# First product of batches 4 to 15 in three float32r passes over 12-bit parts, without Strassen, in blocks of 512 tokens

### Which function is being tuned?

```python
def cond(v, q, W3, b3, W2, b2):          # v: (16, 256, 512), q: (16, 256)
    q_emb = relu(q @ W3 + b3)            # (16, 512)
    v_sum = sum(v, axis=1, keepdims=True)
    x = (256 * v + v_sum) * q_emb[:, None, :]
    return relu(x @ W2 + b2)             # the first product

def ffn(h, weight, rram):                # weight, rram: (512, 512)
    h_q = where(h > 0.33, 0.5, where(h < -0.33, -0.5, 0))
    w_q = where(weight > 0.2, 0.6, where(weight < -0.2, -0.6, 0))
    return einsum('bsd,od->bso', h_q, w_q + rram)   # the second product

out = x + ffn(cond(x, cond_1024, W3, b3, W2, b2), weight, rram)   # float32
```

### What was edited?

Batches 4 to 15 no longer go through Strassen in the first product. w2 and each scaled batch are cut by a bit mask into an upper part of 12 bits and a rest (`hi`, `lo`), and a third operand is formed from both (`df`); each product of 512 tokens is then three float32r passes: hi by hi and lo by lo into a bank, the bank multiplied in place by ScalarE, and df by df on top. The second product has no Strassen either; it goes tile by tile against `wT_lo` and `wT_hi`. The work goes in blocks of two batches (512 tokens), and a block's passes alternate with the projection of the block before. The residual tiles have 12 slots, loads and stores are reordered to fit, and the weight is quantized on VectorE alone. Comment lines that begin with # name the engine.

```diff
--- before.py
+++ after.py
...
-    PAIRS = B // 2
+    BLOCKS = B // 2
+    TILES = TOK // P
+    DIRECT = 2
+    FIRST = 2 * DIRECT
...
+    A = 4096.0
+    UPPER = -4096
...
-        xT = sbuf("xT", [P, 2, KD, 2 * TOK])
-        t_sum = sbuf("t_sum", [P, 4, 2, TOK])
-        hid = sbuf("hid", [P, 2, KD, 2 * TOK], F32R)
+        xT = sbuf("xT", [P, 2, KD, TOK])
+        x_cut = sbuf("x_cut", [P, 2, KD, N])
+        x_hi = sbuf("x_hi", [P, 2, KD, TOK], F32R)
+        x_lo = sbuf("x_lo", [P, 2, KD, TOK], F32R)
+        x_df = sbuf("x_df", [P, 2, KD, TOK], F32R)
+        hid = sbuf("hid", [P, 2, KD, TOK], F32R)
...
+        w2_hi = sbuf("w2_hi", [P, KD, KD, P], F32R)
+        w2_lo = sbuf("w2_lo", [P, KD, KD, P], F32R)
+        w2_df = sbuf("w2_df", [P, KD, KD, P], F32R)
...
# GpSimd, in place of its weight sums, hidden sums and add_pieces
+            for h in range(2):
+                pool.wait_ge(s_w2_cut, 2 * h + 2)
+                for k in (2 * h, 2 * h + 1):
+                    pool.wait_ge(s_w2_hi, k + 1)
+                    nc.gpsimd.tensor_tensor(w2_rest[:, k], w2_sb[:, k], w2_cut[:, k], ALU.subtract).then_inc(s_w2_rest, 1)
+            for k in range(KD):
+                pool.wait_ge(s_w2_lo, k + 1)
+                nc.gpsimd.tensor_tensor(w2_df[:, k], w2_hi[:, k].bitcast(F32), w2_lo[:, k].bitcast(F32),
+                                        ALU.subtract).then_inc(s_w2_df, 1)
+
+            def split(n):
+                b = n // 2
+                s, cols = slot_of(n)
+                pool.wait_ge(s_x_hi, n - FIRST + 1)
+                if b >= DIRECT + 2:
+                    pool.wait_ge(s_two, KD * (b - DIRECT - 1))
+                nc.gpsimd.tensor_tensor(x_lo[:, s, :, cols], xT[:, s, :, cols], x_cut[:, n % 2],
+                                        ALU.subtract).then_inc(s_x_lo, 1)
+
+            for n in range(FIRST, B):
+                split(n)
...
# ScalarE
+            def upper(n):
+                b = n // 2
+                s, cols = slot_of(n)
+                act.wait_ge(s_cut, n - FIRST + 1)
+                if b >= DIRECT + 2:
+                    act.wait_ge(s_two, KD * (b - DIRECT - 1))
+                nc.scalar.copy(x_hi[:, s, :, cols], x_cut[:, n % 2]).then_inc(s_x_hi, 1)
+
+            def turn(b, m):
+                act.wait_ge(s_two, KD * (b - DIRECT) + m + 1)
+                nc.scalar.activation(hid_ps[m][:], hid_ps[m][:], ACT.Copy, scale=-(A + 1.0)).then_inc(s_turned, 1)
...
+            for k in range(KD):
+                act.wait_ge(s_w2_cut, k + 1)
+                nc.scalar.copy(w2_hi[:, k], by_chunk(w2_cut)[:, k]).then_inc(s_w2_hi, 1)
             scale_summed(2)
             scale_summed(3)
-            sum_and_scale(4)
-            sum_and_scale(5)
-            scale_summed(6)
-            copy_p1(1, 0)
-            act.wait_ge(s_coef, len(VECTOR_SUMS))
-            scale(7, (0, 1))
-            copy_p1(1, 1)
-            scale(7, (2, 3))
+            for k in range(KD):
+                act.wait_ge(s_w2_rest, k + 1)
+                nc.scalar.mul(w2_lo[:, k], by_chunk(w2_rest)[:, k], A).then_inc(s_w2_lo, 1)
...
+            accumulate(4)
+            scale(4)
+            upper(4)
+            accumulate(5)
+            scale(5)
+            upper(5)
+            accumulate(6)
+            scale(6)
+            accumulate(7)
+            scale(7)
+            for b in range(DIRECT, BLOCKS):
+                first, ahead = 2 * b + 2, 2 * b + 4
+                turn(b, 0)
+                if first < B:
+                    upper(first)
+                turn(b, 1)
+                if first < B:
+                    upper(first + 1)
+                if ahead < B:
+                    accumulate(ahead)
+                    scale(ahead)
+                turn(b, 2)
+                turn(b, 3)
+                if ahead < B:
+                    accumulate(ahead + 1)
+                    scale(ahead + 1)
...
# VectorE
+            def cut_w2(k):
+                dve.wait_ge(s_w2[k], DMA)
+                nc.vector.tensor_scalar(w2_cut[:, k].bitcast(I32), w2_sb[:, k].bitcast(I32), UPPER, None,
+                                        ALU.bitwise_and).then_inc(s_w2_cut, 1)
+
+            def cut(n):
+                s, cols = slot_of(n)
+                dve.wait_ge(s_xs, KD * (n + 1))
+                if n >= FIRST + 2:
+                    dve.wait_ge(s_x_hi, n - FIRST - 1)
+                    dve.wait_ge(s_x_lo, n - FIRST - 1)
+                    dve.wait_ge(s_x_df, n - FIRST - 1)
+                else:
+                    dve.wait_ge(s_w2_hi, KD)
+                    dve.wait_ge(s_w2_lo, KD)
+                nc.vector.tensor_scalar(x_cut[:, n % 2].bitcast(I32), xT[:, s, :, cols].bitcast(I32), UPPER, None,
+                                        ALU.bitwise_and).then_inc(s_cut, 1)
+
+            def differ(n):
+                b = n // 2
+                s, cols = slot_of(n)
+                dve.wait_ge(s_x_lo, n - FIRST + 1)
+                if b >= DIRECT + 2:
+                    dve.wait_ge(s_three, KD * (b - DIRECT - 1))
+                nc.vector.scalar_tensor_tensor(x_df[:, s, :, cols], x_lo[:, s, :, cols].bitcast(F32), -A,
+                                               x_cut[:, n % 2], ALU.mult, ALU.add).then_inc(s_x_df, 1)
+
+            def direct_hidden(b, m):
+                dve.wait_ge(s_cls, KD * b + m + 1)
+                bank = (hid_ps, out_ps)[b][m]
+                nc.vector.tensor_scalar(hid[:, b, m], bank[:], b2_col[:, m:m + 1], TH_X,
+                                        ALU.add, ALU.is_gt).then_inc(s_hid, 1)
+
+            def hidden(b, m):
+                dve.wait_ge(s_three, KD * (b - DIRECT) + m + 1)
+                if m == 0:
+                    dve.wait_ge(s_out_ps, TILES * (b - 1))
+                nc.vector.tensor_scalar(hid[:, b % 2, m], hid_ps[m][:], th_col[:, m:m + 1], None,
+                                        ALU.is_lt).then_inc(s_hid, 1)
+
+            def finish(b, c):
+                tile = x_res[:, res_tile(b, c)]
+                dve.wait_ge(s_x_res[b], DMA)
+                dve.wait_ge(s_out_ps, TILES * b + c + 1)
+                nc.vector.scalar_tensor_tensor(tile, out_ps[c][:], SC_X, tile, ALU.mult, ALU.add).then_inc(s_out, 1)
+
+            def compare_weight():
+                dve.wait_ge(s_w, QUADS * DMA)
+                nc.vector.tensor_scalar(w_lt, w_in, -TH_W, None, ALU.is_lt).then_inc(s_lt, 1)
+                dve.wait_ge(s_lt, 1)
+                nc.vector.scalar_tensor_tensor(w_in, w_in, TH_W, w_lt, ALU.is_gt, ALU.subtract).then_inc(s_sign, 1)
+
+            def sum_weight(h):
+                rows = slice(h * OB // 2, (h + 1) * OB // 2)
+                dve.wait_ge(s_sign, 1)
+                dve.wait_ge(s_r, QUADS * DMA)
+                nc.vector.scalar_tensor_tensor(w_in[:, rows], w_in[:, rows], SC_W, r_in[:, rows],
+                                               ALU.mult, ALU.add).then_inc(s_wsum, 1)
...
+            def lower_weight(h):
+                cols = COLS[h]
+                dve.wait_ge(s_whi, h + 1)
+                nc.vector.tensor_tensor(wT_lo[:, :, cols], wT[:, :, cols], wT_hi[:, :, cols].bitcast(F32),
+                                        ALU.subtract).then_inc(s_wlo, 1)
...
             prepare_second()
+            for k in range(KD):
+                cut_w2(k)
             prepare(2)
             prepare(3)
+            compare_weight()
+            sum_weight(0)
+            transpose_weight(0)
+            sum_weight(1)
+            transpose_weight(1)
+            for m in range(KD):
+                direct_hidden(0, m)
+            lower_weight(0)
+            lower_weight(1)
             transpose_batch(4)
             transpose_batch(5)
             for m in range(KD):
+                direct_hidden(1, m)
+            cut(4)
+            finish(0, 0)
+            finish(0, 1)
+            cut(5)
+            differ(4)
+            finish(0, 2)
+            finish(0, 3)
+            transpose_batch(6)
+            differ(5)
+            transpose_batch(7)
             dve.wait_ge(s_th, 1)
+            for b in range(DIRECT, BLOCKS):
+                first, ahead = 2 * b + 2, 2 * b + 4
+                if first < B:
+                    cut(first)
+                    cut(first + 1)
+                if ahead < B:
+                    transpose_batch(ahead)
+                finish(b - 1, 0)
+                finish(b - 1, 1)
+                hidden(b, 0)
+                hidden(b, 1)
+                if first < B:
+                    differ(first)
+                    differ(first + 1)
+                if ahead < B:
+                    transpose_batch(ahead + 1)
+                finish(b - 1, 2)
+                finish(b - 1, 3)
+                hidden(b, 2)
+                hidden(b, 3)
+            last = BLOCKS - 1
+            for c in range(TILES - 1):
+                finish(last, c)
...
# TensorE
+            def two_passes(b, m):
```

(152 more changed lines are left out.)

524 lines of the change are left out of this document (38 added, 486 removed).

### What did one profiled run look like?

How to read it: one execution, slowest core, us unless ns; L and a number is a source line. 1 busy time by engine, 2 the same in 40 slices (tenths; PEclk the granted TensorE clock), 3 DMA queues, 4 the chain that set the end, 5 groups by cost and what they waited for, 6 DMA issues and landing times.

```text
span 171.1 us, 2177 instructions
## 1 busy us (share of the span) xinstructions
PE 165.2 (97%) x684; PEld 122.3 (71%) x684; DVE 131.6 (77%) x196; ACT 67.7 (40%) x173; POOL 85.4 (50%) x85
## 2 busy tenths in 40 slices
PE   7989999999899999999999999999999999999991
PEld 2889997777445478687645459997644459999991
DVE  3589997998999997785978878779926167776751
ACT  2154269927202269998109994531000001001000
POOL 3000950659105691560199002758498003999990
PEclk9999999999999999999999999999999999999999
DMA  5999999999700594609949204993293000353166
GB/s 168 223 238 247 234 217 225 219 222 211 137 0 0 129 356 126 124 9 226 377 173 337 107 0 119 329 347 131 82 325 145 0 4 3 121 199 113 66 255 231
DMA packets 31211, 28.99 MB, mean 169 GB/s; under 512 B 1600, under 2 KB 22368, under 8 KB 31200
## 3 DMA queue, kind: packets, MB, share of 16 engines
q1 hardware_dynamic: 30128, 28.07, 60.4%
q10 hardware_dynamic: 1008, 0.79, 1.6%
q0 software_dynamic: 64, 0.00, 0.0%
HBM read 20.47 MB, written 8.39 MB: 169 GB/s over the span
## 4 chain that ended last, share of the span: by engine, by line
PE 92%; issue 1%; DVE 1%; ACT 0%; ACTq 0%
PE out_ps L955 12%; PE hid_ps L955 10%; PE out_ps L932 9%; PE out_ps L1018 8%; PE hid_ps L925 6%; PE hid_ps L883 6%; PE hid_ps L859 6%; PE hid_ps L898 6%; PE hid_ps L906 6%; PE hid_ps L918 6%; PE hid_ps L866 6%; PE hid_ps L1005 5%; PE hid_ps L1010 4%; PE hid_ps L932 2%; ACT xT L430 0%
## 5 line engine op out<-in xcount | busy, mean ns | idle before, releaser
L430 ACT ACTIVATE xT<-xT,coef,q_scale 128x256 f32<-128x256 f32 x64 | 33.9, 592 | 14.0 <-DVE coef L583 7.8
L532 DVE STREAM_TRANSPOSE xT<-x_in 128x1024 f32<-128x1024 f32 x15 | 30.8, 2060 | 0.1
L436 ACT ACTIVATE junk<-xT,q_emb 128x256 bf16<-128x256 f32 x40 | 19.8, 496 | 11.6 <-DVE xT L532 11.4
L370 POOL TENSOR_TENSOR x_res<-x_res,pieces 128x256 f32<-128x256 f32 x8 | 5.9, 734 | 27.3 <-DVE x_res L706 27.3
L486 ACT ACTIVATE pieces<-out_ps 128x256 f32<-128x256 f32 x6 | 2.3, 387 | 32.5 <-PE out_ps L955 29.6
L1018 PE MATMUL out_ps<-xT,w_sb 128*128 128x512 f32 x32 | 14.1, 600 | 0.0
L376 POOL TENSOR_TENSOR x_res<-x_res,pieces 128x256 f32<-128x256 f32 x16 | 13.5, 863 | 0.0
L932 PE MATMUL out_ps<-wT_lo,hid 128*128 128x512 f32 x32 | 13.3, 415 | 0.0
L932 PE MATMUL out_ps<-wT_hi,hid 128*128 128x512 f32 x32 | 12.5, 390 | 0.0
L1018 PEld LDWEIGHTS out_ps<-xT,w_sb 128*128 128x128 f32 x32 | 9.8, 309 | 3.7
L883 PE MATMUL hid_ps<-t_sum,s_mix 128*128 128x512 f32 x24 | 11.4, 595 | 0.7 <-issue 0.7
(11 more groups left out here) (134 smaller groups left out, 415.8 us busy)
## 6 DMA issues: line engine op xcount, KB each, us to landing
x_in<-in_x SPq DMA_DIRECT2D x24, 256.0 KB, 5.4
x_res<-in_x SPq DMA_DIRECT2D x3, 2048.0 KB, 9.2
out<-x_res SPq DMA_DIRECT2D x24, 256.0 KB, 3.6
x_in<-in_x SPq DMA_DIRECT2D x1, 2048.0 KB, 9.8
out<-x_in SPq DMA_DIRECT2D x7, 256.0 KB, 2.1
x_in<-in_x SPq DMA_DIRECT2D x12, 128.0 KB, 6.5
w_sb<-in_L_cond_W SPq DMA_DIRECT2D x4, 256.0 KB, 6.4
x_res<-in_L_ffn_weight SPq DMA_DIRECT2D x4, 256.0 KB, 7.1
```

Of the source, the lines that this page charges most:

```text
L430: nc.scalar.activation(part, part, ACT.Identity, bias=coef[:, n, k:k + 1], scale=q_scale[:, n, k:k + 1]).then_inc(s_xs, 1)
L532: nc.vector.transpose(xT[:, s, :, cols].rearrange("p j (n t) -> p n j t", t=BLK), x_in[:, p % SLOTS, b * NB:(b + 1) * NB].rearrange("p n ( ...
```

### How long did it take before?

| | before |
|---|---|
| device time, median of 3 runs | 173.03 us (172.81 to 173.16) |
| span of the profiled execution | 171.1 us |
| TensorE matmul busy | 165.2 us (97%), 684 instructions |
| VectorE busy | 131.6 us (77%) |
| ScalarE busy | 67.7 us (40%) |
| GpSimd busy | 85.4 us (50%) |
| granted TensorE clock, all 40 slices | 9 tenths or more |
| chain that ended last | TensorE 92% of the span |

### Faster or slower?

The kernel now needs 7.1% more time.

| | before | after |
|---|---|---|
| device time, median | 173.09 us (172.81 to 173.68, 4 runs) | 185.80 us (185.03 to 186.29, 4 runs) |
| ratio after to before | | 1.0715 (95% interval 1.0674 to 1.0756) |
| span of the profiled execution | 171.1 us | 184.5 us |
| TensorE matmul busy | 165.2 us (97%) | 168.1 us (91%) |
| VectorE busy | 131.6 us | 123.7 us |

The account below looks back on a forecast made before the run. The prediction took TensorE to set the end, but its operands to come late at the start: 168.1 us with every operand ready plus 15.5 of waits is about 183.6, stated as 184 us, range 179.5 to 188.5.

Parts of the forecast that it names:

- the work on TensorE itself gets smaller: Whole kernel: six blocks 6.6 us less, projecting 58.4 for 55.3, 1.4 of gaps gone; end near 168.1, 4.9 sooner.
- TensorE starts batch 3 about 1.4 us late: At the start, before batch 3: TensorE waits about 1.4 us for VectorE's four cuts of w2.
- batches 4 and 5 are transposed only at 45 us: First three-pass block: transposed near 45 us (before: 28), upper parts at TensorE at 55.5, lower at 58.
- The idle time up to there: TensorE, from 40 us until the first lower parts at 58: about 9 us idle, only the first projection between.
- ScalarE, with batches 6 and 7 to sum and scale before it multiplies the first bank: Before the first third pass: ScalarE's sums and scaling make TensorE wait another 4 to 5 us.
- 15 to 16 us of waits in all: Start of the kernel: late start and both waits together, 15 to 16 us, entered as 15.5.
- the steady blocks are bound by TensorE alone: Steady blocks: other engines have 14 us of work or less against TensorE's 18.2, so they add no waits.

Follow-up runs that it names:

- fillers in all four gaps: Changed kernel plus 24, 8, 5 and 12 bf16 products into a free bank in TensorE's four early gaps; 183.71 us, ratio 1.0617.
- With fillers in two gaps: Changed kernel plus bf16 products into a free bank, 24 before the first projection and 12 before the first third pass; 185.43 us, ratio 1.0690.

### Why was the prediction right, and what it lacked?

The main cause of the measured 12.7 us: with the change the operands of the first three-pass blocks reach TensorE late, through a chain on VectorE and ScalarE. TensorE waited for about 12 us in all, nearly all of it between 41 and 68.5 us and 0.8 us of it near the end, and the clock that fell behind the idle time cost about 2 us more. Leaving out 7.1 us of weight work on VectorE took 6.9 us off, moving two multiplications on ScalarE ahead of one batch took 3.8 us off, and both together 9.1 us (176.73 against 185.80).

**That the work on TensorE itself gets smaller: right.** The forecast counted 48 passes of 0.228 us for a block of two batches and 7.3 us for its projection, 4.9 us less than before with the gaps of before gone. The steady blocks show 16 passes in 3.63 us, 0.227 each, and no idle time from 75.3 to 173.3 us; the stretch from the direct product on needs 123.8 us against 127.4, and 1.4 us of old gaps are gone. Three passes in place of one float32 product, the multiplication of the bank in place and the loss of Strassen in both products are not what costs. The Trainium skill, "TensorE: Matmul & The Clock Gate", section "Back-to-back issue gap", gives N / 2.4 + 2.5 ns for a product by itself on the warm clock, 216 ns for 512 columns, and about 131 ns for each product in a long stream of weight loads and products. The passes of this trace are such a stream, and their 227 ns lie 5% above the first figure and far from the second; the measured one decides.

**That TensorE starts batch 3 about 1.4 us late, for the four cuts of w2: right in kind, too small.** The cuts took 1.34 us on VectorE, but the product of batches 2 and 3 ended at 41.13 us, where before it ended at 38.86: 2.3 us. In the six profiled variants it ended 1.7 to 2.3 us late. The small multiplication behind batch 2's sum took 0.97 us where before it took 0.29, with GpSimd at work on w2 beside it; that GpSimd is why was not tried.

**That batches 4 and 5 are transposed only at 45 us, the upper parts ready at 55.5 and the lower at 58: right.** The trace has 46.2, 56.4 and 58.9 us. Without the weight's comparing and summing the lower part was used at 52.9 us and the rest of the kernel moved with it. The idle time up to there was put at 9 us and came to 7.2, since the first projection, 1.9 us longer at the lower clock, filled the time until the upper parts came.

**That ScalarE, with batches 6 and 7 to sum and scale before it multiplies the first bank, costs another 4 to 5 us: the order matters, but the reason was not whole.** The wait was 2.9 us (until 68.5 us). From the forecast's own times it does not come out: ScalarE free at 55.5 us, 8.2 us for the two batches and 0.6 for the multiplication end at 64.3, just as TensorE, 6.5 us behind the lower part's 58, is done with what it has. What was left out is that VectorE transposes batch 6 only at 57.7 to 59.6 us, behind the residual sums, and that ScalarE waits 3.2 us for it. That the wait fell near the forecast is in part luck. With the two multiplications ahead of batch 7 the third pass started at 65.05 us, without any wait.

**15 to 16 us of waits in all: too many by 1 to 2, and the clock was missing.** The forecast's own terms, 1.4, 9 and 4 to 5, add up to 14.4 to 15.4. Late start and waits came to 14.1 us, with 0.8 us before the last projection that the forecast did not have. What the sum lacked is the clock. The forecast took every pass at the full 2.4 GHz, as the row of granted clocks had it throughout before. After, the clock stands at 0.52 of full in the stretches behind the two long idle times, and the eight third passes took 3.75 us in place of 1.81; the slow passes add up to 5.0 us. With fillers in all four gaps the clock stayed full and the time was 183.71 us, 2.1 us less. So the 184 came as near to 185.80 as it did in part because two errors offset each other, a little too much waiting and no slow passes; the late operands are what it had right. In the rows the granted clock is at about half or at full, and means of longer stretches (0.71 from 45 to 55 us, 0.76 from 70 to 80 us) are mixtures of the two. That it goes between two levels only stands in the Trainium skill, "TensorE: Matmul & The Clock Gate", section "What's actually happening", and this trace agrees.

**That the steady blocks are bound by TensorE alone: right for the kernel as it is.** No third pass waits from 80 us on. It is close, though: once the first block starts earlier, the second half of that block waits 1.8 us for ScalarE, with the two multiplications moved, and again with the weight work left out, the multiplications moved and fillers in two gaps.

What stays open: whether an order exists in which the full work, weight and all, is fed without a gap; to transpose batch 6 sooner, ahead of the residual sums, is the first thing to try and was not tried. The lowest time here that keeps the whole computation is 182.01 us, and the 176.73 us leave 7.1 us of work out.

### What carries over to other kernels?

A change that makes the busiest engine's work cheaper is to be priced by the time at which its new operands can first be there: count the work on the feeding engines, in their own order, up to the first use, with the waits of one feeding engine for another, and set it against what TensorE has left to do until then. Here 5 us saved on TensorE stood against some 14 us of late start and waits, most of it in one place, the start. Idle time of TensorE has a second price, the slow passes behind it, but only where TensorE and not a feeding engine is what the rest then waits for: of about 5 us of slow passes, about 2 were in the measured time, and in a kernel where ScalarE was next in line the fillers won nothing (176.73 and 176.62 us).

### What did the runs show of the hardware that was not expected?

The granted clock fell behind quite short idle times. With fillers in two gaps, behind 1.95 and 1.18 us with four passes in 1.28 us between them, it was at the lower level from 59 us on (four passes in 2.07 us in place of 1.07); it also fell behind 1.96 and 1.27 us with the weight work left out, and behind 1.93 and 0.86 us with the multiplications moved besides. In the kernel with the change a single wait of 1.3 us before the same passes left it at full, and so did a single wait of 1.8 us at 76 us with only the multiplications moved. A pass of 512 columns in float32r took 0.227 us at full clock, a float32 one 0.858 us, so three passes cost 0.68 us, a fifth less.
